# Two attentions of a two-layer transformer block: another order of steps in the first, sums by halves in the second

### Which function is being tuned?

```python
def _L0_attn_ref(x, Wq, Wk, Wv, Wo):          # x: 8 batches, 512 tokens, 512 channels; 16 heads of 32
    q, k, v = (proj(Wq), proj(Wk), proj(Wv))
    scores = jnp.einsum('bhqd,bhkd->bhqk', q, k) * scale
    w = jnp.where(causal, jax.nn.relu(scores - ATTN_THRESHOLD), 0.0)      # threshold -0.1
    w = w / (jnp.sum(w, axis=-1, keepdims=True) + EPS)
    out = jnp.einsum('bhqk,bhkd->bhqd', w, v)
    return jnp.einsum('btc,oc->bto', out.swapaxes(1, 2).reshape(B, T, C), Wo)

def _L1_attn_ref(x, weight_qkv, weight_out):  # attends over the first axis: 8 positions, 512 sequences
    q, k, v = jnp.split(jnp.einsum('lne,fe->lnf', x, weight_qkv), 3, axis=-1)
    attn = softmax(causal(einsum('lnhd,mnhd->nhlm', q * SCALE, k)))
    out = jnp.einsum('nhlm,mnhd->lnhd', attn, v).reshape(l, n, e)
    return jnp.einsum('lne,fe->lnf', out, weight_out)

x = x + _L0_attn_ref(_layernorm(x), ...)
x = x + _L0_ffn_ref(_layernorm(x), ...)
x = x + _L1_attn_ref(_layernorm(x), ...)
x = x + _L1_ffn_ref(_layernorm(x), ...)
```

### What does the change do?

First attention:

- The last two value products of a batch are made in the first two steps of the next one; the extra steps 16 and 17 are gone. The value projections v1 to v3 are made in steps 0, 3 and 4 of their own batch.
- The output tiles of the batch before move from steps 2, 3, 6 and 7 to steps 7, 8, 9 and 9. Four steps have two fills: a second one follows the value product.
- The ring of weight tiles has four instead of three places, the attention of a quad two instead of one. The scores wait for the weights of each head instead of all four.
- The output is added into the tile of x, and stored from there.
- x of the first batch comes in four transfers. All four weight matrices are staged in the weight ring. The inverse root of the variance is a power on GpSimd instead of a square root on ScalarE and a reciprocal on VectorE.

Second attention: the products over m positions are summed by additions of halves; for m = 1 the product goes straight to the result.

```diff
 X_RING = 3
+W_RING = 4
-yt = sb("a_yt", [P, ST, C])
-w = sb("a_w", [P, 3, 4, SEQ])
-attn = sb("a_attn", [P, SEQ])
+w = sb("a_w", [P, W_RING, 4, SEQ])
+attn = sb("a_attn", [P, 2, SEQ])
...
-        TURN = [("q", 1), ("k", 1), ("o", 0), ("o", 1), ("q", 2), ("k", 2), ("o", 2), ("o", 3), ("q", 3), ("k", 3),
-                ("x", 0), ("x", 1), ("x", 2), ("x", 3), ("q", 0), ("k", 0), ("v", 0), ("v", 1), ("v", 2), ("v", 3)]
-        AT_STEP = [[n] for n in range(16)] + [[16, 17], [18, 19]]
+        AT_STEP = [[("v", 1)], [("q", 1)], [("k", 1)], [("v", 2)], [("v", 3)], [("q", 2)], [("k", 2)], [("o", 0)],
+                   [("o", 1)], [("o", 2)], [("q", 3)], [("k", 3)], [("x", 1)], [("x", 3)], [("k", 0)], [("v", 0)]]
+        LATE = {9: ("o", 3), 11: ("x", 0), 12: ("x", 2), 13: ("q", 0)}
...
 # TensorE
             def scores(s, b):
...
-                if not (isinstance(b, int) and b == 0 and s == 0):
-                    pe.wait_ge(sc_taken, b * (4 * N_STEP) + 4 * s)
...
                     for r in range(4):
+                        if start and not (first(b) and s == 0):
+                            pe.wait_ge(sc_taken, b * (4 * STEPS) + 4 * (s - 1) + r + 1)
...
             def batch(b, last):
-                for s in range(N_STEP + 2):
-                    if s < N_STEP:
-                        scores(s, b)
-                    for n in AT_STEP[s]:
-                        if not skipped(b, n, last):
-                            operands_ready(TURN[n], b)
-                            pe.wait_ge(pj_taken[n % 2], earlier_on_bank(b, n))
-                            fill(TURN[n], n % 2)
...
+                for s in range(STEPS):
+                    scores(s, b)
+                    side(b, last, s, False)
                     if s >= 2:
...
                         values(s - 2, b)
+                    elif not first(b):
+                        values(STEPS - 2 + s, b - 1)
+                    side(b, last, s, True)
...
 # GpSimd, instead of ScalarE's Sqrt and VectorE's reciprocal
+            def root(b):
+                pool.wait_ge(var_ready, b + 1)
+                nc.gpsimd.tensor_tensor(rstd[:], mean_var[:, :, 1], minus_half[:], ALU.pow).then_inc(rstd_ready, 1)
...
 # ScalarE
             def batch(b, last):
...
+                for s in range(STEPS):
+                    if s == 2 and not first(b):
+                        take_numerator(QUADS - 1, b - 1)
+                    elif s >= 6 and s % ST == 2:
+                        take_numerator(s // ST - 1, b)
+                    weights(s, b)
+                    for late in (False, True):
+                        for what in made(b, last, s, late):
+                            take(what, use(b, what), None if first(b) and what == ("v", 2) else b)
+                    if s in (0, 4) and not first(b):
+                        attn_high(2 if s == 0 else 3, b - 1)
+                    elif s in (10, 12):
+                        attn_high(0 if s == 10 else 1, b)
...
 # VectorE
-                    dve.tensor_tensor(yt[:, j, :], x_tile(b, j), pj[:, bank, :], ALU.add).then_inc(pj_taken[bank], 1)
+                    dve.tensor_tensor(x_tile(b - 1, j), x_tile(b - 1, j), out, ALU.add).then_inc(pj_taken[bank(u)], 1)
...
 # second attention, VectorE
                 vs = v[:, bass.ds(side * POS, m), :].rearrange("p m (h d) -> p m h d", h=HEADS)
...
-                dve.tensor_reduce(ao[:, l % Q_RING, :], prod[:, 0:m, :].rearrange("p m c -> p c m"), AX.X, ALU.add)\
-                    .then_inc(ao_ready, 1)
+                weights = e[:, 0:m, :].unsqueeze(3).broadcast_to([P, m, HEADS, HD])
+                if m == 1:
+                    dve.tensor_tensor(ao[:, l % Q_RING:l % Q_RING + 1, :].rearrange("p m (h d) -> p m h d", h=HEADS),
+                                      vs, weights, ALU.mult).then_inc(ao_ready, 1)
+                    return
+                steps.mark(dve.tensor_tensor(prod[:, 0:m, :].rearrange("p m (h d) -> p m h d", h=HEADS), vs, weights,
+                                             ALU.mult))
+                steps.wait()
+
+                while m > 2:
+                    half = m // 2
+                    steps.mark(dve.tensor_tensor(prod[:, 0:half, :], prod[:, 0:half, :], prod[:, m - half:m, :], ALU.add))
+                    steps.wait()
+                    m -= half
+                dve.tensor_tensor(ao[:, l % Q_RING, :], prod[:, 0, :], prod[:, 1, :], ALU.add).then_inc(ao_ready, 1)
```

More of the change, by code:

```diff
@@ L110, in first_attention @@
         den = ps("a_den", [P, SEQ])
+        x_first = [sem(f"a_x_first{i}") for i in range(ST)]
         x_loaded = sem("a_x_loaded")
@@ new lines, in first_attention @@
+        LATE = {9: ("o", 3), 11: ("x", 0), 12: ("x", 2), 13: ("q", 0)}
+        TURN = [what for s in range(STEPS) for what in AT_STEP[s] + ([LATE[s]] if s in LATE else [])]
+        OPENING = [("x", 0), ("x", 1), ("x", 2), ("x", 3), ("q", 0), ("k", 0), ("v", 0)]
+        NEXT = TURN.index(("x", 0))
+        OUTS = sum(kind == "o" for kind, _ in TURN)
+        PER_TURN = len(TURN)
+        HIGHS = sum(kind in "xqk" for kind, _ in TURN)
+        assert PER_TURN % 2 == 0 and TURN[NEXT:NEXT + 4] == OPENING[:4]
@@ new lines, in first, with use, opening, made_for @@
+        def first(b):
+            return isinstance(b, int) and b == 0
+        def use(b, what):
+            n = TURN.index(what)
+            before = len(OPENING) + n
+            return b, before - (sum(kind == "o" for kind, _ in TURN[:n]) if first(b) else OUTS)
+        def opening(what):
+            return 0, OPENING.index(what)
+        def made_for(b, what):
+            return opening(what) if first(b) else use(b - 1, what)
+        def uses_before(u):
+            return u[0] * PER_TURN + u[1]
@@ new lines, in bank, with on_bank_before, highs_before, made @@
+        def bank(u):
+            return u[1] % 2
+        def on_bank_before(u):
+            return u[0] * (PER_TURN // 2) + u[1] // 2
+        def highs_before(b, what):
+            n = TURN.index(what)
+            return b * HIGHS + sum(kind in "xqk" for kind, _ in OPENING) + sum(kind in "xqk" for kind, _ in TURN[:n])
+        def made(b, last, s, late):
+            names = ([LATE[s]] if s in LATE else []) if late else AT_STEP[s]
+            return [what for what in names if not (first(b) and what[0] == "o")
+                    and not (last and TURN.index(what) >= NEXT)]
@@ L169, in batches, with closing, output_use @@
+        def closing(i):
+            return BATCHES - 1, len(OPENING) + NEXT - OUTS + i
+        def output_use(b, i):
+            return use(b + 1, ("o", i)) if b + 1 < BATCHES else closing(i)
         def batches(eng, batch):
@@ L178, in _ @@
         def _(sp):
+            by_tile = x_dram.rearrange("(t p) c -> p t c", p=P)
             def load_x(b):
[L180 to L188, removed]
-            for b in range(BATCHES):
[L191 to L195, removed]
+                sp.dma_start(xt[:, ST * (b % X_RING):ST * (b % X_RING + 1), :], by_tile[:, ST * b:ST * (b + 1), :])\
+                    .then_inc(x_loaded, 16)
+            for i in range(ST):
+                sp.dma_start(xt[:, i, :], by_tile[:, i, :]).then_inc(x_first[i], 16)
+            for k, src in enumerate((wq, wk, wv, wo)):
+                sp.dma_start(w[:, k, :, :], src.rearrange("(c p) o -> p c o", p=P)).then_inc(w_loaded[k], 16)
+            load_x(1)
+            sp.wait_ge(x_loaded, 16)
+            load_x(2)
+            for b in range(BATCHES):
+                for i in (ST - 2, ST - 1):
+                    u = output_use(b, i)
+                    sp.wait_ge(pj_taken[bank(u)], on_bank_before(u) + 1)
+                sp.dma_start(x1.rearrange("(t p) c -> p t c", p=P)[:, ST * b:ST * (b + 1), :],
+                             xt[:, ST * (b % X_RING):ST * (b % X_RING + 1), :]).then_inc(y_stored, 16)
                 if b + X_RING < BATCHES:
                     sp.wait_ge(y_stored, 16 * (b + 1))
-                    sp.wait_ge(x_loaded, 16 * (b + X_RING))
+                    sp.wait_ge(x_loaded, 16 * (b + X_RING - 1))
                     load_x(b + X_RING)
@@ L204, in _, with batch @@
         def _(pool):
-            nc.gpsimd.memset(eps[:], LN_EPS).then_inc(zeroed, 1)
+            nc.gpsimd.memset(minus_half[:], -0.5).then_inc(zeroed, 1)
             nc.gpsimd.memset(shift[:], ATTN_SHIFT).then_inc(zeroed, 1)
-            def batch(b):
-                for s in range(N_STEP):
+            pool.wait_ge(zeroed, 2)
+            def root(b):
+                pool.wait_ge(var_ready, b + 1)
+                nc.gpsimd.tensor_tensor(rstd[:], mean_var[:, :, 1], minus_half[:], ALU.pow).then_inc(rstd_ready, 1)
+            def batch(b, last):
+                for s in range(STEPS):
                     kc = s % ST
-                    pool.wait_ge(sc_taken, b * (4 * N_STEP) + 4 * s + 4)
-                    nc.gpsimd.tensor_tensor(carrier[:, s % 4:s % 4 + 1], eps[:], eps[:], ALU.add)
```

(163 more changed lines are left out.)

164 lines of the change are left out of this document (47 added, 117 removed).

### What does the profiler show before the change?

How to read it: one execution, slowest core, us unless ns; L and a number is a source line. 1 busy time by engine, 2 the same in 40 slices (tenths; PEclk the granted TensorE clock), 3 DMA queues, 4 the chain that set the end, 5 groups by cost and what they waited for, 6 DMA issues and landing times. The chain is left out here.

```text
span 3048.7 us, 36653 instructions
## 1 busy us (share of the span) xinstructions
PE 2625.2 (86%) x11665; PEld 1461.2 (48%) x11666; DVE 1359.8 (45%) x2738; ACT 722.7 (24%) x1420; POOL 846.9 (28%) x1222
## 2 busy tenths in 40 slices
PE   7999999996699999599999799998949997488886
PEld 4556556563345544244444344443424443365654
DVE  4344443433132223022222599999876665122221
ACT  4444444442111111011111221121212221011110
POOL 1111111111011212233332342232004777444443
PEclk9999999998799999799999899998969778799998
DMA  2000000002601000322222211010032111399996
GB/s 97 1 28 28 28 28 28 11 4 90 233 14 28 14 28 0 138 90 93 90 90 83 85 50 35 21 41 14 1 83 71 62 60 45 96 247 259 262 251 167
DMA packets 116769, 235.55 MB, mean 77 GB/s; under 512 B 25952, under 2 KB 35296, under 8 KB 116704
## 3 DMA queue, kind: packets, MB, share of 16 engines
q10 hardware_dynamic: 34368, 89.67, 9.5%
q0 software_dynamic: 32640, 62.60, 8.6%
q1 hardware_dynamic: 49696, 82.45, 8.2%
HBM read 167.62 MB, written 67.03 MB: 77 GB/s over the span
## 5 line engine op out<-in xcount | busy, mean ns | idle before, releaser
L1313 PE MATMUL d_qkv_p<-w_p,d_xnT 128*128 128x512 f32 x768 | 346.7, 596 | 3.2 <-ACT d_xnT L1372 3.2
L1085 PE MATMUL c_up<-w,c_xgT 128*128 x576 | 273.6, 598 | 1.6 <-ACT c_xgT L1111 1.6
L378 ACT ACTIVATE a_w<-a_sc,a_shift 128x256 f32<-128x256 f32 (+3 forms) x512 | 229.0, 533 | 183.4 <-PE a_sc L280 183.4
L720 PE MATMUL b_up<-b_xnT,w_p 128*128 128x512 f32 x512 | 241.0, 634 | 25.1 <-DVE b_hT L931 25.1
L1313 PEld LDWEIGHTS d_qkv_p<-w_p,d_xnT 128*128 128x128 f32 x768 | 142.1, 191 | 160.6 <-issue 157.0
L1709 POOL DMA_INDIRECT table<-e_token_now,e_slot_now x192 | 194.3, 1012 | 60.0 <-issue 60.0
L213 POOL TENSOR_TENSOR a_carrier<-a_eps 128x1 f32<-128x1 f32 x128 | 26.2, 205 | 616.6 <-ACT a_w L378 616.6
L1330 PE MATMUL d_op<-d_wo,d_aoT 128*128 128x512 f32 x256 | 135.3, 678 | 66.1 <-ACT d_aoT L1390 66.0
L720 PEld LDWEIGHTS b_up<-b_xnT,w_p 128*128 128x128 f32 x512 | 104.2, 206 | 155.7 <-issue 129.8
L1085 PEld LDWEIGHTS c_up<-w,c_xgT 128*128 128x128 f32 x576 | 105.0, 192 | 107.3 <-issue 107.3
L1068 PE MATMUL c_yp<-w,c_hT 128*128 x288 | 137.5, 600 | 8.3 <-DMA w<-in_w_down_dram 7.4
(11 more groups left out here) (282 smaller groups left out, 4841.1 us busy)
## 6 DMA issues: line engine op xcount, KB each, us to landing
wg_ring<-in_w_gate_dram ACTq DMA_DIRECT2D x60, 384.0 KB, 4.8
wu_ring<-in_w_up_dram ACTq DMA_DIRECT2D x60, 384.0 KB, 6.0
wd_ring<-in_w_down_dram ACTq DMA_DIRECT2D x60, 384.0 KB, 7.1
expert_rows<-c_y ACTq DMA_DIRECT2D x72, 256.0 KB, 2.0
a_xt<-in_x_dram SPq DMA_DIRECT2D x8, 1024.0 KB, 5.3
x<-a_yt SPq DMA_DIRECT2D x8, 1024.0 KB, 4.3
X<-x SPq DMA_DIRECT2D x8, 1024.0 KB, 14.3
rows<-b_xn SPq DMA_DIRECT2D x8, 1024.0 KB, 5.8
```

The lines of the kernel that those rows point to most:

```text
L378: nc.scalar.activation(w[:, s % 3, r, P * kc:SEQ], sc[:, r, P * kc:SEQ], ACT.Relu, bias=shift[:], scale=ATTN_SCALE).then_inc(sc_taken, 1)
L720: ins = pe.matmul(up[:, 2 * (f % 2) + k, :], w[:, c, P * f:P * (f + 1)], xnT[:, c, :], start=(c == 0), stop=(c == CC - 1))
L1085: ins = pe.matmul(up[:, p, :], xgT[:, p, P * c:P * (c + 1)], w13[:, bass.ds(e * CC + c, 1), :].rearrange("p a f -> p (a f)"), start=(c == ...
L1313: ins = pe.matmul(qkv_p[:, j, :], xnT[:, l % 2, P * c:P * (c + 1)], w_p[:, c, C * j:C * (j + 1)], start=(c == 0), stop=(c == CC - 1))
```

### What were the times without the change?

| what | us |
|---|---|
| time, median of 3 runs (3045.03 to 3052.18) | 3047.22 |
| the profiled execution: its time | 3050.29 |
| its span | 3048.7 |
| TensorE busy, matmuls (86% of the span) | 2625.2 |
| VectorE busy (45%) | 1359.8 |
| ScalarE busy (24%) | 722.7 |
| Relu of the first attention (line 378), 512 calls of 533 ns on the mean | 229.0 |
| reduction over the positions in the second attention (line 1495), 32 calls | 124.2 |
| TensorE waits for the first normalised x (line 239, once) | 15.2 |
| VectorE waits for the exponentials of ScalarE (line 1483, six times) | 21.5 |

### Did it help?

The kernel now needs 2.3% less time.

The changed kernel took 2979.02 us (median of 4 runs, 2974.83 to 2980.37), the kernel before 3046.12 us on the same chip (4 runs, 3043.78 to 3052.18). The ratio is 0.9774, with a 95% interval of 0.9757 to 0.9792. The profiled execution took 2980.08 us with a span of 2978.4 us, against 3050.29 and 3048.7 us before. TensorE is as busy as it was (2624.1 us), VectorE works 1304.5 us, 55.3 us less.

A forecast was written before the change was run, and what follows sets the result against it. The prediction took VectorE to bound the second attention and TensorE the first. From 3047 us it subtracted 47 for the second and 42 for the first (net 37 plus 5 for the clock): 2958 us, between 2938 and 2986.

The forecast's parts named there:

- The sums: Second attention: additions of halves, priced like multiplications of the same size, cost about 70 us instead of the reductions' 124.2.
- What of it reaches the end: Second attention, bound by VectorE: the stage gains about 47 us from the cheaper sums, after deductions.
- the first positions of a chunk: Second attention: VectorE already waits there for ScalarE's exponentials, so the saving is lost; 5 us taken off.
- dependent steps: Second attention: the 36 additional dependent steps of the sums give back about 2 us.
- The first attention: First attention, bound by TensorE: the new order gains net about 37 us, perhaps 5 more from the clock.
- the clock: First attention: the granted clock dips at fewer gaps, perhaps 5 us more gain.
- The wait for the last quad's low half: First attention: outputs moved five steps later no longer wait at seven borders, only at the closing one; about 27 us.
- The wait of the scores for the weights: First attention: earlier values placed between the first two score steps remove about 14 of 18.1 us of waiting.
- The query projection right behind the last transposed tile: First attention: four Relus of 533 ns on ScalarE come first; charged 1 us for each of seven batches.
- The opening: Start of the first attention: x in four pieces and no square root on ScalarE may give 3 us.

### Why the prediction held, and where it missed

**The main cause.** The kernel became 67.1 us faster (3046.12 to 2979.02, where 2958 and 2938 to 2986 had been forecast) mainly because VectorE, which was busy for 127.85 of 136.87 us in a middle chunk of the second attention, has 53.6 us less to do there: additions of halves take 70.6 us where the strided reductions took 124.2. With the sums alone the kernel took 3007.16 us against 3051.71 of the kernel before on the same chip, 44.6 us less. The rest is the first attention's order: alone it gave 24.6 us (3027.07 us).

**The sums were priced rightly.** The prediction took the additions at the durations of multiplications of the same size, which gave about 70 us; they take 70.6. The Trainium skill, VectorE: DVE Perf Modes, section "The TRN2 errata — SBUF-src ops pay a fixed extra latency per instruction", gives (N+151)/0.96 ns for an fp32 addition of N elements, which is 2291 ns for 2048. This trace agrees: 2292 ns.

**What of it reaches the end was sized too high.** The prediction took off 5 us for the first positions of a chunk, where VectorE waits for ScalarE, and 2 us for dependent steps, and came to 47 us. The stage is 42.8 us shorter, so 10.8 of the 53.6 us were lost. Most of it, 8.2 us, was lost in one place: of 13.4 us less work in each chunk, three chunks became 12.3 to 13.1 us shorter, the last one only 5.2. In the last chunk VectorE has no x of a next chunk to put together, its waits for the exponentials grow from 9.6 to 15.5 us, and the positions in which it waits last TensorE's 14.6 us each, as they did in the kernel before. The direction was right, but TensorE, which stands behind ScalarE's wait, was not priced. With all additions but one left out, 51.2 us of work, the kernel took 2955.78 us and the stage fell by just 29.8 us (534.0 to 504.2), to TensorE's pace.

**The first attention was sized too high, and this is the step that failed: net 37 us and 5 for the clock, where 26.3 came by the traces of the two kernels and 24.6 by the run with this order alone.** By its terms:

- The wait for the last quad's low half: 27 us expected to go, 27.6 gone (33.9 to 6.3 us). Right.
- The wait of the scores for the weights: about 14 of 18.1 us expected to go. The listed wait fell to 0.3 us, but part of it lives on under another name. The scores now wait head by head, inside a group that the profile counts as busy. One of four weight loads in a row that wait in this way for ScalarE (start us, duration us; in brackets the idle time before, and its releaser):

```profile
72.53 0.18 PEld L319 LDWEIGHTS a_sc<-a_q_h,a_k_h 32*128 32x128 f32 x1 [0.40 <-ACT a_w L399]
```

  The groups of the scores' first product (busy us, mean ns | idle before), first of the kernel before, then after:

```profile
L280 PE MATMUL a_sc<-a_q_h,a_k_h 32*128 32x256 f32 (+3 forms) x512 | 54.0, 411 | 18.5 <-ACT a_w L378 18.1
```

```profile
L319 PE MATMUL a_sc<-a_q_h,a_k_h 32*128 32x256 f32 (+3 forms) x512 | 62.3, 413 | 1.4 <-ACT a_w L399 0.3
```

  The mean of a matmul is the same (411 and 413 ns), the time that the group covers is 8.3 us longer. This is waiting between its matmuls, and the prediction counted it as gone: of the 18.1 us some 9.5 were saved.
- The query projection right behind the last transposed tile: charged with 1 us a batch, it waits 2.19 us (15.3 us in seven batches, where that line had 4.3 us of such waits before, so 1.6 us a batch more), and the transpositions wait 0.4 us a batch for the low halves of earlier tiles, where there was no such wait before. The mechanism, four Relus of ScalarE ahead of the copy, was the one named; with both waits the size was off by a factor of two. With the projection one step later the kernel took 2974.95 us (ratio 0.976 to the kernel before, interval 0.9732 to 0.9788, against 0.9774: no difference that the whole time can show) and the stage was 7.2 us shorter in its trace.
- The opening: 3 us expected, nothing came. x is normalised earlier (TensorE's first wait 13.4 instead of 15.2 us), but ScalarE splits the first weight before it takes the transposed tiles, the third transposition waits 2.9 us (0.8 before), and the first query projection starts at 21.83 us, where it was 21.61.
- The first batch, not priced at all: its last value product ends at 121.8 us, 3.1 us later than before (118.7). This is a rough measure, since by then TensorE has made one projection less and two steps of scores more than before. The outputs of a batch before are what fills steps 7 to 9, and the first batch has none. There the scores run into the Relus. A line of the changed kernel's timeline (start us, duration us) and one of its windows (TensorE busy in the second place, the granted clock behind POOL):

```profile
71.46 2.09 PE L319 MATMUL a_sc<-a_q_h,a_k_h 32*128 32x384 f32 x4
```

```profile
78.00:88.00 10.00, 10.00 (x59) 6.27 (x61) 2.60 (x4) 3.33 (x9) 1.95 (x4) 0.81 0.00 0
```

  Four matmuls that need 0.45 us in the kernel before take 2.09 us here, those of the next step 1.99 instead of 0.39: 3.2 of the 8.3 us above. The granted clock is at half speed for part of the time after; before, it was full in the same 10 us (1.00). That these waits are why the first batch ends later, or why the clock fell, was not tried.
- The clock: 5 us expected. A batch had one dip to half speed in nearly every case before and after, worth 1.55 us (a batch of the changed kernel with a dip takes 85.05 us, the one without 83.5). So this gave little.
- A gain that was not priced: TensorE's value products waited for VectorE's sums in the kernel before, and no longer do after (us in total, times, longest us):

```profile
PE a_num L293 <- DVE a_sums L457: 4.6, 9, 1.0
```

  The miss would have been larger by these 4.6 us without it.

Added up, TensorE waits 27.6 us less by these rows (the low half 27.6, the weights 9.5, the sums 4.6 and the first x 1.8 less; the query projection 11.0 and the transpositions 4.9 more), near the 26.3 us of the stage. Seen by batches, over the steady ones the change is worth 3.9 us each (88.9 to 85.05 us), about 29 us in all; the first batch takes 3 back.

The range held the time because the two large terms, 53.6 us of VectorE's work and 27.6 us of one wait, were read from rows, and because the shortfalls, 4 and 16 us, were small beside them. Both went the same way, and together they used up most of the 28 us between the forecast and the upper end of the range.

### What carries over to other kernels?

When work is taken from the engine that bounds a stage, first measure the period of the second-busiest engine at full clock (here 14.61 us for a position against VectorE's 15.5 after the change): it says how much of the saving arrives, and that the next saving of the same kind will hardly arrive at all. A wait that is moved from the front of a group of instructions to between its members disappears from the list of waits but not from the time: compare the busy time of the same group in both kernels, at equal count and equal mean of one. And where two products follow each other inside one step, look at what the copying engine has queued ahead of the copy between them.

### What did the runs show of the hardware?

A strided reduction on VectorE costs hardly more over two positions, a little more over three and much more from four on. In the kernel before, line 1495 reads its inner dimension with a stride of 512 elements, line 1472 reads as many elements in a row (groups by form, busy us, mean ns | idle before):

```profile
L1472 DVE TENSOR_REDUCE d_s<-d_prod 128x128 f32<-128x4096 f32 x4 | 17.7, 4420 | 0.1
...
L1495 DVE TENSOR_REDUCE d_q<-d_prod 128x512 f32<-128x2048 f32 x4 | 14.9, 3717 | 0.1
...
L1472 DVE TENSOR_REDUCE d_s<-d_prod 128x64 f32<-128x2048 f32 x4 | 9.1, 2286 | 0.1
...
L1495 DVE TENSOR_REDUCE d_q<-d_prod 128x512 f32<-128x1536 f32 x4 | 7.7, 1912 | 0.1
...
L1472 DVE TENSOR_REDUCE d_s<-d_prod 128x48 f32<-128x1536 f32 x4 | 7.0, 1753 | 0.1
...
L1495 DVE TENSOR_REDUCE d_q<-d_prod 128x512 f32<-128x1024 f32 x4 | 4.9, 1235 | 0.1
...
L1472 DVE TENSOR_REDUCE d_s<-d_prod 128x32 f32<-128x1024 f32 x4 | 4.9, 1220 | 0.1
```

Eight positions take 7190 ns with the stride against 4420 in a row, four 3717 against 2286, but three only 1912 against 1753 and two 1235 against 1220. The Trainium skill, SBUF — State Buffer, section "Door 1: The DMA port swizzle", says that SBUF has lines of 16 bytes and that each access that crosses to a new line pays a penalty. For four and eight positions the trace agrees in direction (1.63 times as long in both); for two positions, where every access also lands on a new line, it shows hardly any (1.01 times), and the measurement decides. Whether the number of positions or the order of the operands makes this difference was not tried.

A wait for two semaphores, one of which had come long before, was filed under issue, as if TensorE waited for nothing (15.3 us in seven waits); the ends of the other engines' instructions gave the true releaser, and moving the consumer one step later confirmed it (4.4 us).

The last stage, the same code in all kernels, took from 428.0 to 444.8 us in the profiled executions. Effects of a few microseconds are better read from the stage that was changed than from the whole.
